# Graph attention on eight cores: a second tile per graph in f16 halves, row-sum additions in turn on two engines

### What is the reference?

```python
# x (16, 1024, 256), adj (16, 1024, 1024), zeros and ones, float32
h = relu(layernorm(x))
Wh = einsum('bnf,of->bno', h, W)
att = (Wh @ a1)[:, :, None] + (Wh @ a2)[:, None, :]
att = _bn(att, g1, b1)                 # batch norm, per node
att = where(att >= 0, att, 0.2 * att)
att = _bn(att, g2, b2)
att = softmax(att, axis=2) * adj
h_prime = einsum('bij,bjo->bio', att, Wh)
x = x + elu(_bn(h_prime, g3, b3))      # per feature, over all graphs and nodes
# layers 1 to 3 (products with adj, MLP, masked attention) follow, on the core's own two graphs
```

### What does the change do?

Tile 5 of each graph but the first is split as tile 1 is. The additions of the row sums keep their number on each engine but are dealt out in turn: the odd tiles on GpSimd, the even ones on VectorE (before: 1, 2, 4, 6 on GpSimd and 3, 5, 7 on VectorE). The programs of TensorE, ScalarE and VectorE follow new fixed orders; each is shown for one graph of the steady part. The front part, which writes `Wh` of the split tiles as f16 halves, follows `SPLIT` too.

```diff
-SPLIT = (1,)
+SPLIT = (1, 5)
...
 @block.gpsimd
             for i in range(B + LAG):
-                add(i - 1, 6)
                 add(i, 1)
-                add(i, 2)
-                add(i, 4)
+                add(i, 3)
+                add(i, 5)
+                add(i, 7)
...
 @block.tensor
-            for i in range(4, B + LAG):
-                sums(i - 2)
-                products(i - 2, 5)
-                products(i - 2, 6)
-                if i - 2 == B - 1:
-                    spread_last()
-                products(i - 2, 7)
-                products(i - 1, 0)
-                products(i - 1, 1)
-                products(i - 1, 2)
-                products(i - 1, 3)
-                products(i - 1, 4)
+            for i in range(0, 15):
+                products(i, 0)
+                products(i, 1)
+                products(i, 2)
+                products(i, 3)
+                products(i, 4)
+                products(i, 5)
+                sums(i)
+                products(i, 6)
+                products(i, 7)
...
+            products(15, 5)
+            sums(15)
+            products(15, 6)
+            spread_last()
+            products(15, 7)
...
 @block.scalar
-            for i in range(5, B + LAG):
-                exp(i - 2, 3)
-                take(i - 3, 0)
-                take(i - 3, 1)
-                relu(i - 2, 6)
-                exp(i - 2, 4)
-                relu(i - 2, 7)
-                exp(i - 2, 5)
-                squares(i - 4, 0)
-                relu(i - 1, 0)
-                exp(i - 2, 6)
-                place_e(i - 1)
-                relu(i - 1, 1)
-                exp(i - 2, 7)
-                relu(i - 1, 2)
-                exp(i - 1, 0)
-                exp(i - 1, 1)
-                relu(i - 1, 3)
-                relu(i - 1, 4)
-                squares(i - 4, 1)
-                exp(i - 1, 2)
-                relu(i - 1, 5)
-                high(i - 1, 1)
+            for i in range(3, 14):
+                exp(i - 1, 5)
+                relu(i - 1, 7)
+                relu(i, 0)
+                high(i - 1, 5)
+                exp(i - 1, 6)
+                relu(i, 1)
+                place_e(i)
+                exp(i - 1, 7)
+                squares(i - 2, 0)
+                relu(i, 2)
+                exp(i, 0)
+                exp(i, 1)
+                relu(i, 3)
+                relu(i, 4)
+                exp(i, 2)
+                relu(i, 5)
+                exp(i, 3)
+                take(i - 1, 0)
+                high(i, 1)
+                take(i - 1, 1)
+                relu(i, 6)
+                exp(i, 4)
+                squares(i - 2, 1)
...
 @block.vector
-            for i in range(4, B + LAG):
-                mask(i - 1, 1)
-                logits(i - 1, 3)
-                logits(i - 1, 4)
-                low(i - 1, 1)
-                mask(i - 1, 2)
-                add(i - 1, 3)
-                mask(i - 1, 3)
-                logits(i - 1, 5)
-                logits(i - 1, 6)
-                logits(i - 1, 7)
-                mask(i - 1, 4)
-                norm(i - 2, 0)
-                add(i - 1, 5)
-                mask(i - 1, 5)
-                logits(i, 0)
-                logits(i, 1)
-                mask(i - 1, 6)
-                add(i - 1, 7)
-                norm(i - 2, 1)
-                invert(i - 1)
-                logits(i, 2)
-                mask(i - 1, 7)
-                mask(i, 0)
+            for i in range(3, 15):
+                mask(i - 1, 0)
+                logits(i - 1, 2)
+                invert(i - 2)
+                logits(i - 1, 3)
+                mask(i - 1, 1)
+                add(i - 1, 2)
+                mask(i - 1, 2)
+                logits(i - 1, 4)
+                logits(i - 1, 5)
+                low(i - 1, 1)
+                mask(i - 1, 3)
+                add(i - 1, 4)
+                mask(i - 1, 4)
+                norm(i - 2, 0)
+                mask(i - 1, 5)
+                logits(i - 1, 6)
+                logits(i - 1, 7)
+                low(i - 1, 5)
+                mask(i - 1, 6)
+                add(i - 1, 6)
+                logits(i, 0)
+                logits(i, 1)
+                mask(i - 1, 7)
+                norm(i - 2, 1)
```

More of the change, by code:

```diff
@@ L1443, in spread_last @@
                 mm.then_inc(last_spread, 1)
[L1445 to L1467, removed]
-            for i in range(4, B + LAG):
-                sums(i - 2)
-                products(i - 2, 5)
-                products(i - 2, 6)
-                if i - 2 == B - 1:
-                    spread_last()
-                products(i - 2, 7)
-                products(i - 1, 0)
-                products(i - 1, 1)
-                products(i - 1, 2)
-                products(i - 1, 3)
-                products(i - 1, 4)
+            for i in range(0, 15):
[8 more added lines that the diff above has]
+                products(i, 7)
+            products(15, 0)
+            products(15, 1)
+            products(15, 2)
+            products(15, 3)
+            products(15, 4)
+            products(15, 5)
[3 more added lines that the diff above has]
+            products(15, 7)
         @block.scalar
@@ L1549, in _ @@
             relu(0, 3)
+            exp(0, 2)
             relu(0, 4)
-            exp(0, 2)
             relu(0, 5)
             exp(0, 3)
+            relu(0, 6)
             exp(0, 4)
-            relu(0, 6)
             relu(0, 7)
             exp(0, 5)
+            relu(1, 0)
+            exp(0, 6)
+            relu(1, 1)
             place_e(1)
-            exp(0, 6)
-            relu(1, 0)
-            relu(1, 1)
             exp(0, 7)
+            relu(1, 2)
             exp(1, 0)
-            relu(1, 2)
+            relu(1, 3)
             exp(1, 1)
-            relu(1, 3)
+            relu(1, 4)
             exp(1, 2)
-            relu(1, 4)
+            relu(1, 5)
             exp(1, 3)
+            relu(1, 6)
             take(0, 0)
+            high(1, 1)
             take(0, 1)
-            relu(1, 5)
-            high(1, 1)
-            relu(1, 6)
             exp(1, 4)
+            exp(1, 5)
             relu(1, 7)
-            exp(1, 5)
+            relu(2, 0)
+            exp(1, 6)
+            relu(2, 1)
+            high(1, 5)
             place_e(2)
-            exp(1, 6)
-            relu(2, 0)
             exp(1, 7)
-            relu(2, 1)
             relu(2, 2)
@@ L1588, in _ @@
             exp(2, 2)
+            relu(2, 5)
+            exp(2, 3)
+            take(1, 0)
             high(2, 1)
-            relu(2, 5)
-            take(1, 0)
-            exp(2, 3)
             take(1, 1)
@@ new lines, in _ @@
+            exp(13, 5)
+            relu(13, 7)
+            relu(14, 0)
+            high(13, 5)
+            exp(13, 6)
+            relu(14, 1)
+            place_e(14)
+            exp(13, 7)
+            squares(12, 0)
+            relu(14, 2)
+            exp(14, 0)
+            exp(14, 1)
+            relu(14, 3)
+            squares(12, 1)
+            relu(14, 4)
+            exp(14, 2)
+            exp(14, 3)
+            high(14, 1)
+            take(13, 0)
+            take(13, 1)
+            relu(14, 5)
@@ new lines, in _ @@
+            relu(14, 6)
+            exp(14, 4)
+            relu(14, 7)
+            exp(14, 5)
+            squares(13, 0)
+            relu(15, 0)
+            high(14, 5)
+            exp(14, 6)
+            relu(15, 1)
+            place_e(15)
+            exp(14, 7)
+            relu(15, 2)
+            exp(15, 0)
+            relu(15, 3)
+            exp(15, 1)
+            relu(15, 4)
+            squares(13, 1)
+            exp(15, 2)
+            relu(15, 5)
+            exp(15, 3)
+            take(14, 0)
@@ L1637, in _ @@
+            high(15, 1)
+            take(14, 1)
+            relu(15, 6)
+            exp(15, 4)
+            exp(15, 5)
+            relu(15, 7)
+            squares(14, 0)
+            high(15, 5)
+            exp(15, 6)
+            exp(15, 7)
+            squares(14, 1)
+            take(15, 0)
+            squares(15, 0)
+            squares(15, 1)
         @block.vector
@@ L1714, in _ @@
             logits(0, 1)
+            logits(0, 2)
             mask(0, 0)
-            logits(0, 2)
             logits(0, 3)
             mask(0, 1)
+            add(0, 2)
+            mask(0, 2)
             logits(0, 4)
             logits(0, 5)
-            mask(0, 2)
-            add(0, 3)
             mask(0, 3)
+            add(0, 4)
+            mask(0, 4)
             logits(0, 6)
             logits(0, 7)
-            mask(0, 4)
             mask(0, 5)
-            add(0, 5)
+            add(0, 6)
@@ L1729, in _ @@
+            mask(0, 6)
             logits(1, 0)
             logits(1, 1)
-            add(0, 7)
-            mask(0, 6)
             mask(0, 7)
+            logits(1, 2)
             mask(1, 0)
-            logits(1, 2)
             logits(1, 3)
-            mask(1, 1)
             invert(0)
```

(81 more changed lines are left out.)

### Where does the old version spend its time?

The page is one execution under the profiler, slowest core; times in us unless marked ns, Lnnn a source line. Parts: engine busy times, 40 slices in busy tenths (PEclk is TensorE's granted clock), DMA queues, the critical chain, the costliest instruction groups (busy, mean ns, idle before and its releaser), DMA issues. The chain is left out here.

```text
span 942.3 us, 15625 instructions; the slowest of 8 cores (929.2 to 942.3 us)
## 1 busy us (share of the span) xinstructions
PE 857.5 (91%) x6000; PEld 522.1 (55%) x6000; DVE 783.9 (83%) x1216; ACT 662.1 (70%) x774; POOL 298.4 (32%) x176
## 2 busy tenths in 40 slices
PE   2799999864979999999999999999949999999998
PEld 2689898752434444444444444444515655766787
DVE  3989858998989999999999889999587865869852
ACT  2789967976768888999888889888254152443640
POOL 2344410003425344434434434434120113323420
PEclk9999999656998999999999999999959999999999
DMA  8389525551798678987788878667040002203001
GB/s 240 98 271 294 197 90 186 156 161 45 266 272 241 185 241 280 293 249 241 229 259 239 259 251 275 235 213 249 11 124 1 23 2 67 87 26 113 1 24 67
DMA packets 59033, 159.29 MB, mean 169 GB/s; under 512 B 5584, under 2 KB 28624, under 8 KB 55376
## 3 DMA queue, kind: packets, MB, share of 16 engines
q1 hardware_dynamic: 56368, 154.11, 50.9%
q0 software_dynamic: 2592, 4.20, 3.0%
HBM read 145.51 MB, written 16.97 MB: 172 GB/s over the span
## 5 line engine op out<-in xcount | busy, mean ns | idle before, releaser
L1413 PE MATMUL c_p_u<-c_masked,wh 128*128 128x512 f32 x904 | 398.4, 598 | 6.7 <-DVE c_masked L1658 5.9
L1413 PEld LDWEIGHTS c_p_u<-c_masked,wh 128*128 128x128 f32 x904 | 171.8, 192 | 212.7 <-issue 197.4
L1362 POOL TENSOR_TENSOR c_acc<-c_acc,c_prob 128x1024 f32<-128x1024 f32 x48 | 135.9, 2831 | 194.6 <-ACT c_prob L1508 136.0
L1508 ACT ACTIVATE c_prob<-c_y,exp_bias,bend_sign 128x1024 f32<-128x1024 f32 x128 | 156.6, 1232 | 28.6 <-DVE c_masked L1658 14.9
L1658 DVE TENSOR_TENSOR c_masked<-c_prob,adjr 128x1024 f32<-128x1024 f32 x128 | 161.0, 1277 | 4.2 <-issue 3.2
L1645 DVE SCALAR_TENSOR_TENSOR c_y<-c_p_e,line_scale,c_y 128x1024 f32<-128x1024 f32 x127 | 156.8, 1266 | 7.5 <-ACT c_y L1490 6.8
L1490 ACT ACTIVATE c_y<-eb,relu_bias,relu_scale 128x1024 f32<-128x1024 f32 x125 | 152.4, 1232 | 1.6
L1362 POOL TENSOR_TENSOR c_acc<-c_prob 128x1024 f32<-128x1024 f32 x16 | 44.4, 2773 | 59.4 <-ACT c_prob L1508 59.4
L1362 DVE TENSOR_TENSOR c_acc<-c_acc,c_prob 128x1024 f32<-128x1024 f32 x48 | 58.5, 1219 | 1.3 <-ACT c_prob L1508 1.2
L2020 POOL TENSOR_TENSOR adjr<-adjr,d_kept 128x1024 f32<-128x1024 f32 x16 | 40.0, 2513 | 56.3 <-DMA adjr<-in_adj 56.3
L188 POOL TENSOR_TENSOR a_rstd<-a_ve,minus_half 128x8 f32<-128x8 f32 x16 | 26.3, 1644 | 51.7 <-DVE a_ve L62 51.5
(11 more groups left out here) (477 smaller groups left out, 1746.5 us busy)
## 6 DMA issues: line engine op xcount, KB each, us to landing
adjr<-in_adj_t SPq DMA_DIRECT2D x128, 512.0 KB, 7.5
wh<-wh_dram SPq DMA_DIRECT2D x14, 1024.0 KB, 10.3
wh_dram<-d_adjt SPq DMA_DIRECT2D x10, 1024.0 KB, 9.0
d_zx<-in_x SPq DMA_DIRECT2D x8, 1024.0 KB, 9.6
eb<-e_dram SPq DMA_DIRECT2D x16, 512.0 KB, 6.6
adjr<-in_adj SPq DMA_DIRECT2D x16, 512.0 KB, 3.4
c_rinv_all<-z_dram SPq DMA_DIRECT2D x15, 512.0 KB, 5.9
b_tb<-tau_dram SPq DMA_DIRECT2D x9, 512.0 KB, 5.0
```

What stands on the lines that cost most here:

```text
L1362: e.tensor_tensor(acc[:, b % 2, :], first, prob[:, g % PR, :], ALU.add).then_inc(acc_done, 1)
L1413: mm = e.matmul(p_u[:, o, half(h)], w, p, start=(t == 0 and n < 2), stop=(t == T - 1 and n >= len(terms) - 2), skip_group_check=True)
L1508: e.activation(prob[:, g % PR, :], y[:, g % YR, :], ACT.Exp, bias=shift[:, t, b:b + 1], scale=sg[:, t:t + 1]).then_inc(exp_done, 1)
```

### How long did it take before?

| what | value |
|---|---|
| time, median of 3 runs | 944.13 us (943.5 to 944.9) |
| profiled execution, its own time | 944.05 us |
| profiled execution, span of the slowest core | 942.3 us (cores 929.2 to 942.3) |
| TensorE (PE) busy | 857.5 us, 91% |
| VectorE (DVE) busy | 783.9 us, 83% |
| ScalarE (ACT) busy | 662.1 us, 70% |
| GpSimd (POOL) busy | 298.4 us, 32% |
| granted TensorE clock, mean of the cores | 0.952 to 0.956 |
| attention's last products end | 683.5 us from the start |

### What was expected?

TensorE was taken to bound the attention before, VectorE after. Up to 3 us in the steady part plus up to 7 us at the end, less 4 to 5 us of waits, gave about 6 us: 938.0 us, range 930.5 to 946.5.

### Faster or slower?

New time over old: 1.049, so slower.

| what | before | changed |
|---|---|---|
| median of 4 runs beside each other | 944.5 us | 991.1 us |
| ratio | | 1.049 (95% interval 1.0461 to 1.0518) |
| profiled execution, span of the slowest core | 942.3 us | 992.0 us |
| spans of the cores | 929.2 to 942.3 us | 964.3 to 992.0 us |
| all 128 masks, VectorE busy | 161.0 us | 210.4 us |

The change costs 46.6 us. The attention's end moves by 51 us, so the loss lies there.

The account below looks back on a forecast made before the run.

Parts of the forecast that it names:

- The additions only trade places: Row sums in the attention: three additions stay on VectorE and four on GpSimd, so the new deal adds no time.
- TensorE sets the pace before, and VectorE will behind the change: Steady attention: TensorE falls from 27.41 to about 26.5 us per graph, VectorE needs 27.23; gain at most 3 us.
- the term: VectorE's work per graph in the steady attention: 27.41 - 1.40 + 1.22 = 27.23 us.
- The waits that remain, 0.3 us per graph: VectorE in the steady attention: waits of 0.3 us per graph remain and take 4 to 5 us back.
- the strongest counter-case of 955 us: VectorE's waits on GpSimd and TensorE stay 1.40 us, a graph takes 28.6 us; chance of any slower result 0.22.
- The end, up to 7 us: Attention's end: TensorE catches up and needs only 3.5 us after the last mask, before 10.8; up to 7 us freed.
- The net gain of 6 us: Whole kernel: 10 us from steady part and end, less 4 to 5 us of waits, about 6 us net.

### Why was the prediction wrong?

**What the loss is.** The change was forecast at 938 us and took 991.1, against 944.5 before. The main cause is that one of GpSimd's additions of the row sums and a VectorE instruction with both inputs in SBUF do not run at once: masks, `low` and norms were each held up, to 3.4 us in place of 1.2. In the new orders two of GpSimd's four additions per graph start where VectorE goes on from such an instruction to a mask, and a mask then takes 3.4 us in place of 1.2. On the slowest core a graph takes 31.38 us in place of 27.41. With GpSimd's additions cut to 64 of 1024 columns, all else as changed, the masks took 1.22 us on the mean, a graph 27.07 us and the kernel 931.8 us; the same cut in the old kernel moved it by 2 us only (941.4, ratio 0.9983). With two norms moved behind their masks and all work kept, one of the two stops went and the other stayed in part of the graphs, and the kernel took 955.6 us. On one of its cores, with the addition begun 0.38 us into a mask each time, a graph took 29.20 us where the addition got in ahead of the next mask, and 27.04 us where it waited (5.33 us in all) until the logits. The profile after shows it on two cores of one run: where the addition starts 0.02 us ahead of the mask, the mask takes 3.42 us; where the mask is 0.01 us ahead, it takes 1.22 us and the addition 3.42.

By the Trainium skill, page "SBUF — State Buffer", section "Who interferes with whom", a VectorE instruction with two SBUF inputs contends with a GpSimd instruction that reads SBUF, the pair of ports being an exclusive lock, while one with at most one SBUF input, outside the two-port modes, does not contend. The trace agrees on both: 3.42 us against 1.21 for a mask, and no stop for logits, one of whose two tensors lies in PSUM (2.46 us for two, beside an addition at 403.36).

**The step that failed.** "The additions only trade places (three on VectorE, four on GpSimd, as before)" was priced at nothing; it cost 4.35 us per graph on the slowest core. Their count is the same, but not what they run beside. In the kernel before, two of the four begin within the last SBUF instruction ahead of two logits and are done before the logits are (412.00 to 415.21, logits 412.90 to 415.37), and two fall on VectorE's waits. GpSimd's rows of that kernel showed it too: 3.21 us for one addition in one place, 2.38 us in another, for the same shape. The rows read for the forecast were those of TensorE and VectorE alone.

**TensorE sets the pace before, and VectorE will behind the change: right.** The forecast had TensorE at 26.5 us per graph and VectorE's work at 27.23 us with the second `low`. With GpSimd's additions cut to 64 columns VectorE is busy for 50.00 us of 50 and a graph takes 27.07 us, so the term was 0.16 us too high. Part of that is the second `low`, counted at its duration of 1.22 us: the next instruction starts 1.13 us behind its start. TensorE waits there, which its busy time hides: three f32 tiles that take 10.30 us elsewhere (404.93 to 415.23) take 10.91 us (418.50 to 429.41), and the split tile starts 0.06 us behind the end of its `low`. Less these 0.61 us TensorE needs 26.46 us.

**The waits that remain, 0.3 us per graph, and the strongest counter-case of 955 us: wrong in kind.** The counter-case had the price of the coupling to GpSimd and TensorE as waits for semaphores, 1.40 us per graph. VectorE waits for 2.2 us in all between 300 and 650 us in the changed kernel; the loss is 4.35 us per graph inside instructions, three times that and of another kind.

**The end, up to 7 us: not in the changed kernel, and elsewhere not as told.** The forecast had TensorE finish 3.5 us behind the last mask, as VectorE would be the slower one. In the changed kernel the products end 17.5 us behind the last mask (734.5 against 717.0), not nearer than before (10.8 us). TensorE has to sum the last graph's rows ahead of its tiles 6 and 7, waits 2.4 us for GpSimd's last addition, which began within the last mask, and then runs eight products in 6.59 us in place of 3.60. With GpSimd's additions cut short the last mask still lies 13.4 us ahead of the end (658.7 and 672.1). Yet most of the 7 us is freed there: from the last graph's `low` of tile 1 to the end it is 27.4 us (644.76 to 672.12) in place of 33.3 (650.25 to 683.51), 5.9 us less. TensorE catches up at that `low`: its products of the tile start 0.06 us behind the `low`'s end in place of 5.1 us. The same cut in the old kernel leaves the 33.3 us as they were.

**The net gain of 6 us: there without the collisions, and larger.** With GpSimd's additions cut short the kernel is 13 us faster than before, of which the cut alone would give 2 us. The forecast had up to 3 us in the steady part, up to 7 at the end, and 4 to 5 lost to waits. By `low` of tile 1 in graphs 2 and 15 a graph takes 27.17 us on the mean in the slowest core (291.49 to 644.76 us) and 27.72 us in the old kernel's (289.83 to 650.25 us), 7 us over 13 graphs. Part of that is chance of the slowest core: the means over all eight cores are 27.24 and 27.49 us, 3.3 us over 13 graphs. The end gives 5.9 us, and the waits forecast are not there. So the second split was sound; its orders were not. Moving VectorE's steps so that GpSimd's additions of tiles 5 and 1 meet logits gave 953.5 us; the addition of tile 7 still stood over the end of its logits and cost 0.97 us per graph. Single graphs reached 27.04 us with all of GpSimd's work; that an order exists which does so in every graph and reaches 932 us was not shown.

**What was no cause.** TensorE's granted clock fell to 0.90 to 0.97 in stretches of 50 us in the changed kernel's steady part (2.4 GHz for most of it, 1.2 for the rest), where it was 1.00 before. It follows TensorE's waits: behind a wait of 2.89 us eight products took 5.37 us, behind one of 0.89 us, in the kernel with two more additions beside logits, 3.75 us. VectorE, nearly without rest all the while, sets the pace, so the clock cost little but at the end. Core 3 of the changed kernel bears this out: its clock was 1.00 throughout from 300 to 650 us, and a graph still took 29.18 us, with its one stop.

### What carries over to other kernels?

Before work is dealt out between GpSimd and VectorE, lay both timelines over each other: each GpSimd instruction on SBUF needs a stretch of VectorE work with an operand in PSUM that is at least as long as itself (here 2.35 us against a pair of logits of 2.39 us), and it must start no later than that stretch. A collision mostly shows as no wait: look for a group whose mean is far above its median (1644 against 1214 ns), or for one shape with two durations on GpSimd. Where two engines start within 0.02 us of each other the outcome changes from core to core, so read more than one core.

### What did the runs show of the hardware?

- An addition of 128 x 1024 f32 on GpSimd takes 2.35 us alone and up to 5.50 us when it waits behind VectorE; the profile counts this wait as its own duration. The same holds on VectorE: 1.21 us and up to 3.45 us.
- An addition that begins inside a VectorE instruction does not always get in at its end. With the norms behind the masks, additions begun 0.38 us into mask 4 on one core got in at its end (3.05 us in all) or only behind two masks and a norm (5.33 us), from one graph to the next. In the changed kernel most of those begun 0.36 to 0.41 us into mask 4 waited through the norm as well (4.18 us), and a few got in at the mask's end (3.06 us). What decides that was not found.
- The stop shows in two ways: as a long instruction (3.42 us), or as idle time put down to "issue" (2.14 us ahead of a mask of 1.23 us).
- Behind a wait of 2.89 us TensorE ran eight f32 instructions in 5.37 us, behind one of 0.89 us in 3.75 us.
